# Layer 0 of a four-layer graph network: the signs of the eigenvalue search's polynomials move from GpSimd to ScalarE

## The diff under test

GpSimd's comparison (`>= 0`, minus 0.5, which gives -0.5 or 0.5) is replaced by ScalarE's sign function with a bias of 1e-30 (which gives -1 or 1). The product of two neighbouring signs is then 1 or -1 in place of 0.25 or -0.25, so the factor that joins the counts is 0.5 in place of 2.0. GpSimd took the signs as soon as the chunk was ready and the signs before it were compared; ScalarE takes them after `finish` of a fixed step and stream: of the chunks of the first iteration, the first after `(lstm[6], 1)` and the second after `(lstm[0], 1)` of the second iteration; of those of the second iteration, after `(lstm[5], 1)` and `(lstm[9], 0)`.

```diff
-        self.index = t.sb("index", [P, 1])
+        self.index, self.tiny = t.sb("index", [P, 1]), t.sb("tiny", [P, 1])
...
-        pool.wait_ge(self.set_up, 3)
+        G.memset(self.tiny[:], 1e-30).then_inc(self.set_up, 1)
+        pool.wait_ge(self.set_up, 4)
...
-    def take_signs(self, pool, r, q):
+    def take_signs(self, act, r, q):
         number = r * CHUNKS + q
-        pool.wait_ge(self.chunk_ready, number + 1)
+        act.wait_ge(self.chunk_ready, number + 1)
         if number:
-            pool.wait_ge(self.agree_ready, number)
-        self.nc.gpsimd.tensor_scalar(self.sign[:], self.poly[:, q % 2, 1:CHUNK + 2, :], 0.0, 0.5, ALU.is_ge,
-                                     ALU.subtract).then_inc(self.signs_ready, 1)
+            act.wait_ge(self.agree_ready, number)
+        self.nc.scalar.activation(self.sign[:], self.poly[:, q % 2, 1:CHUNK + 2, :], ACT.Sign,
+                                  bias=self.tiny[:]).then_inc(self.signs_ready, 1)
...
-        self.link(dve, r, V.scalar_tensor_tensor(counts, counts, 2.0, b, ALU.mult, ALU.add))
+        self.link(dve, r, V.scalar_tensor_tensor(counts, counts, 0.5, b, ALU.mult, ALU.add))
...
         @block.gpsimd
...
-                for q in range(CHUNKS // 2):
-                    search.take_signs(pool, i // 2, i % 2 * (CHUNKS // 2) + q)
...
         @block.scalar
...
+            signs_beside = ({(lstm[6], 1): 0}, {(lstm[0], 1): 1, (lstm[5], 1): 2, (lstm[9], 0): 3})
...
             act.wait_ge(prepared, 1)
+            act.wait_ge(search.set_up, 4)
...
                         finish(s, i, step)
+                        if (step, s) in signs_beside[i % 2]:
+                            search.take_signs(act, i // 2, signs_beside[i % 2][step, s])
...
-            dve.wait_ge(search.set_up, 3)
+            dve.wait_ge(search.set_up, 4)
```

## What the kernel has to compute

```python
h = jnp.maximum(_layernorm(x, axis=-1), 0.0)
x = x + _L0_gnn_ref(h, adj, ...)     # two graph convolutions, then LSTMs over windows of p = 1..4 nodes
h = jnp.maximum(_layernorm(x, axis=-1), 0.0)
x = x + _L1_gnn_ref(h, adj, ...)     # _, U = eigh(L_norm); U.T @ h, two linear maps, U @ ...
h = jnp.maximum(_layernorm(x, axis=-1), 0.0)
x = x + _L2_gnn_ref(h, adj, ...)
h = jnp.maximum(_layernorm(x, axis=-1), 0.0)
x = x + _L3_gnn_ref(h, adj, adj, ...)
```

## Where the time went without the edit

| what | us |
|---|---|
| time, median of 3 runs | 2171.93 (2171.27 to 2171.97) |
| profiled execution | 2169.31 |
| its span in the trace | 2167.6 |
| TensorE busy in the span | 1852.9 (85%) |
| VectorE | 1345.1 (62%) |
| ScalarE | 1276.4 (59%) |
| GpSimd | 361.5 (17%) |

### One profiled run, no edit

One profiled execution on the slowest core, in us unless ns is written; L12 is line 12 of the kernel. 1 busy time (PEld: TensorE's weight loads), 2 busy tenths in 40 slices (PEclk: granted clock), 3 DMA queues, 4 the chain that ended last, 5 costly groups with the idle time before them and its releaser, 6 DMA issues. The chain is left out here.

```text
span 2167.6 us, 28046 instructions
## 1 busy us (share of the span) xinstructions
PE 1852.9 (85%) x7903; PEld 1275.8 (59%) x7903; DVE 1345.1 (62%) x5400; ACT 1276.4 (59%) x3263; POOL 361.5 (17%) x934
## 2 busy tenths in 40 slices
PE   4777777499899998999999709889687999999999
PEld 3556566457474756566674506556335676676676
DVE  5888888767877887778778776666472122121121
ACT  4666666476666666675656417787664544444542
POOL 3444444310200111110001012122000000000000
PEclk9999999999999999999999959999798999999999
DMA  5000000000000000000000000010140000000000
GB/s 205 1 1 1 1 1 1 1 1 1 1 1 0 1 0 1 1 1 1 1 1 1 1 7 39 40 40 20 52 143 1 20 20 16 15 20 11 20 20 20
DMA packets 14201, 39.42 MB, mean 18 GB/s; under 512 B 2784, under 2 KB 5216, under 8 KB 13664
## 3 DMA queue, kind: packets, MB, share of 16 engines
q1 hardware_dynamic: 14048, 37.65, 4.8%
HBM read 20.86 MB, written 16.78 MB: 17 GB/s over the span
## 5 line engine op out<-in xcount | busy, mean ns | idle before, releaser
L1333 ACT ACTIVATE layer_gates<-layer_bank,layer_weights_gate_bias 128x256 f32<-128x256 f32 (+2 forms) x624 | 333.5, 560 | 165.6 <-PE layer_bank L1276 154.6
L1276 PE MATMUL layer_bank<-layer_state,layer_weights_w_hh 128*128 128x256 f32 (+2 forms) x768 | 272.4, 436 | 0.0
L2044 PE MATMUL layer_bank<-layer_mixed,layer_w 128*128 128x512 f32 x512 | 223.5, 592 | 0.0
L1017 ACT ACTIVATE layer_normed<-network_x,layer_norm_shift,layer_norm_scale 128x128 f32<-128x128 f32 x400 | 164.7, 481 | 86.8 <-DVE layer_norm_shift L1009 86.8
L1274 PE MATMUL layer_bank<-layer_nodes_by_two,layer_weights_w_ih 128*128 128x512 f32 x416 | 200.9, 604 | 17.0 <-DVE layer_nodes_by_two L1414 17.0
L1003 POOL TENSOR_TENSOR layer_norm_scale<-layer_norm_variance,constant_neg_half 128x8 f32<-128x8 f32 x50 | 88.1, 1762 | 621.8 <-DVE layer_norm_variance L998 621.8
L1276 PEld LDWEIGHTS layer_bank<-layer_state,layer_weights_w_hh 128*128 128x128 f32 x768 | 145.3, 189 | 67.3 <-issue 30.6
L2044 PEld LDWEIGHTS layer_bank<-layer_mixed,layer_w 128*128 128x128 f32 x512 | 95.5, 190 | 111.4 <-issue 111.4
L545 POOL TENSOR_SCALAR multisection_signs<-multisection_polynomials 128x1088 f32<-128x1088 f32 x16 | 62.7, 3920 | 575.9 <-DVE multisection_polynomials L600 575.9
L1274 PE MATMUL layer_bank<-layer_nodes_by_four,layer_weights_w_ih 128*128 128x256 f32 x480 | 143.4, 393 | 16.9 <-DVE layer_nodes_by_four L1437 16.2
L320 PE MATMUL reduction_ps_av_rows<-graph_lap,reflectors_columns 128*128 128x127 f32 (+62 forms) x252 | 87.0, 442 | 78.0 <-DVE reflectors_columns L384 78.0
(11 more groups left out here) (371 smaller groups left out, 3957.1 us busy)
## 6 DMA issues: line engine op xcount, KB each, us to landing
x_kept<-network_x SPq DMA_DIRECT2D x16, 512.0 KB, 2.6
network_x<-x_kept SPq DMA_DIRECT2D x16, 512.0 KB, 3.6
result<-network_x SPq DMA_DIRECT2D x32, 256.0 KB, 2.0
layer_weights_w_ih<-in_w_ihT SPq DMA_DIRECT2D x1, 1024.0 KB, 24.3
layer_weights_w_hh<-in_w_hhT SPq DMA_DIRECT2D x1, 1024.0 KB, 25.7
layer_w<-in_l_w SPq DMA_DIRECT2D x1, 512.0 KB, 4.0
layer_w<-in_l_w SPq DMA_DIRECT2D x1, 256.0 KB, 4.0
layer_weights_wg<-in_wg SPq DMA_DIRECT2D x2, 64.0 KB, 24.7
```

The costliest lines, as they stand in the source:

```text
L1017: ins = self.nc.scalar.activation(out[:, b, :], x[:, b, :], ACT.Relu, bias=self.shift[s][:, b:b + 1], scale=self.scale[s][:, b:b + 1])
L1276: mm = MM(out, w_hh[:, p - 1, q * P:(q + 1) * P], state[s][:, 0:columns_of(p)], start=False, stop=True)
L1333: activated[s].done(A(gate[s][:, q, 0:n], gate_bank(s, step, q)[:, 0:n], ACT.Tanh if q == 2 else ACT.Sigmoid, bias=bias[:, k:k + 1]), (i, ...
L2044: mm = MM(to[:], w2[:, k, m * P:(m + 1) * P], T2[s][:, k, :, :], start=(k == 0), stop=(k == 1))
```

## Measured

New time over old: 0.996, so close to no change.

The kernel after takes 2162.66 us (median, 2161.62 to 2163.61); beside it the kernel before took 2171.6 us. The ratio is 0.996 (95% interval 0.9949 to 0.997): 8.9 us faster, 6.5 to 11 us by the interval. The time lies within the predicted range, at its lower end.

A forecast was written before the change was run, and what follows sets the result against it. TensorE, busy 92 to 95 of each 100 us, was taken to bound the kernel where the change acts. 6.2 us won from stalls against 4 us added by signs gave about -2 us, 2170 us, range 2162 to 2178 us.

The forecast's parts named there:

- GpSimd's shorter list: GpSimd's own 16 x 3.92 us leaving its list was claimed worth nothing by itself, since GpSimd has idle time to spare.
- The comparison causes VectorE's 0.77 us: Second rescaling operation on VectorE, 0.994 against 0.224 us: the 0.77 us taken as a wait, 12.3 us over 16 chunks.
- Two of four chunks reach the end, 6.2 us: Of the stalls after a round's four chunks, two were counted as reaching TensorE: 8 x 0.77 = 6.2 us come back.
- 0.5 us of each sign at two of four places passes through, 4 us: ScalarE's signs after (lstm[0], 1) and (lstm[9], 0), other stream's gates directly behind: 0.5 us of each of 8 added, 4 us.
- no change: Whole kernel: about -2 us, 2170 us, the same by the bound of 0.2%; chance 0.42, against faster 0.36, slower 0.22.
- A table load on either side is unlikely: Around each sign function on ScalarE: 1.28 us loads would cost up to 41 us more; held unlikely, line 341 running without one.

## Review

### Why the prediction was right in its range and in the cause of the gain, and wrong in the price of the signs

**The main cause of the 8.9 us.** GpSimd's comparison, which took the signs, held the second of VectorE's small rescaling operations for 0.77 us after each chunk of the eigenvalue search (0.994 us against 0.226 us after the change, in all 16 places: four rounds of four chunks). Behind the first two chunks of each round that delay ended as idle time of TensorE. With the comparison put back beside ScalarE's signs, its result unused, for just these two chunks, the kernel took 2169.9 us against 2162.7 us; TensorE's two waits for the states behind them went back from 13.1 and 4.9 us to 16.1 and 7.9 us. That is 8 x 0.77 = 6.1 us. 1.3 us more came from waits for ordinary states behind the third and the fourth chunk of the last round, which are gone. Together 7.3 us of TensorE's waiting (54.0 us before, 46.7 us after), within the measured interval of 6.5 to 11 us. GpSimd's shorter list is not what gave the time: the only wait for GpSimd that the traces list in layer 0, one of VectorE's at its end (1245 us), was 1.1 us before and 1.2 us after.

**"The comparison causes VectorE's 0.77 us": right.** Put back for all chunks, it made the operation 0.994 us long again in all 16 places. When GpSimd only wrote a constant at the same moments, it stayed at 0.225 us: this GpSimd instruction, which reads nothing, does not hold it. That GpSimd's reading does fits this; the constant left out the arithmetic too and took 1.0 us in place of 3.9, so the reading alone is not shown.

**"Two of four chunks reach the end, 6.2 us": right in size, wrong in place.** The prediction took the last chunk as its example, from the last round, and gave no reason for the number two; that the number came out is luck. The fourth chunk's stall was idle time of TensorE in the last round only (0.78 us). The first and the second chunk count in every round, since VectorE works without a gap from there to the state for which TensorE waits: the stall at 505 us was read as idle time of TensorE at 518.8 us (1.21 us before, 0.43 us after). The start times of the LSTM states in the traces of before and after, compared one by one, show it in the first round: 0.75 us are lost at the first chunk and 0.76 us at the second, and stay lost; the 0.75 us of the third are back at 619 us, 25 us later, and the 0.77 us of the fourth by 641 us.

**"0.5 us of each sign at two of four places passes through, 4 us": this step failed.** It turned 6 us of gain into 2 us and so into "no change", the outcome that the prediction held likeliest, at 2170 us. With ScalarE taking the sign of one column in place of 1088, 0.91 us shorter in 16 places, the kernel took 2162.0 us against 2162.7 us: ScalarE's new 19 us cost nothing that is resolved, some 0.2 us by the starts of the LSTM states. TensorE's wait for ScalarE's gates was 1.0 us before and 1.1 us after. The wrong step reasoned that gates stand directly behind the sign; what decides is whether TensorE runs out of work before they are done, and ScalarE's waits for TensorE in this stage (154.6 us for gates alone, before) said that it mostly doesn't. Of the 6.7 us by which the sum missed, 4 are this term and 1.3 the waits of the last round; the rest is not placed. The measured time lies 0.7 us above the range's lower end, for which no sum was given, so that the range held is in part luck.

**But free isn't cheap.** With every sign taken twice the kernel took 2180.9 us, 18.2 us more than after the change (14.1 us with the differences in TensorE's mean clock taken out by a line fitted through all executions, "at equal clock"), of 19 us added. And with the comparison put back for the third chunk too, the stall of 0.77 us and the sign together cost what neither costs alone: TensorE then waits 0.48 us for ScalarE's gates behind that sign in each of the first three rounds. So the price of the stall depends on which kernel it is put into: for all chunks 9.9 us at equal clock beside the signs, 8.4 us without them.

**"A table load on either side is unlikely": right.** The kernel after has the same three table loads as before (at 21.5, 23.4 and 453.1 us, 1.28 us each), none beside a sign function that stands between sigmoid and tanh (517 to 1219 us).

**What stays open.** The difference at equal clock between before and after (8.4 us, 0.9 either way) is about 1 us more than TensorE's waits explain (7.3 us). In the two traces the LSTM states bear the waits out: the kernel before is 0.74 us ahead of the one after at layer 0's first state and 6.72 us behind at its last, 7.5 us lost, with six falls of TensorE's clock in each. Where the other 1 us would be is not shown.

### What to carry to other kernels

An instruction whose time is far above that of its twin of the same shape (0.99 against 0.23 us) may be held by another engine; look at which one started just before it, and follow the lost time to the wait of the engine that bounds the stage, which can be 13 us later. Work given to an engine that waits for the bottleneck is free only until its room at that place is used: test it by taking the work away, since doubling it measures the second helping. And read which places count from a round in the middle, not from the last one, where the work beside it is missing.

### What the hardware showed that was not expected

GpSimd's comparison is 3.92 us long in the trace, but it held VectorE for 0.77 us only, and only one instruction: the next one, with two inputs in SBUF too, took its 0.225 us while GpSimd's had 2.7 us to go (506.40 us against 509.09 us in the kernel before). The Trainium skill, "SBUF — State Buffer", section "Who interferes with whom", says that a VectorE instruction with two SBUF inputs contends with a GpSimd instruction that reads SBUF and not with one that only writes it; 0.994 us beside the comparison and 0.225 us beside the fill with a constant agree. The Trainium skill, "SBUF — State Buffer", section "SBUF: two separate sides", says that whoever starts first keeps the ports for its whole instruction. Here VectorE's operation began 0.20 us after GpSimd's (505.37 and 505.17 us) and was held for 0.77 us, so the hold was over about 1.0 us into GpSimd's 3.92 us, a quarter of it; this is an estimate from these rows, and the measurement decides.

GpSimd's fill with a constant held what the comparison did not: VectorE's operation with one input, the fourth of the rescaling, took 0.300 us in place of 0.195 us and ended at 506.49 us, 0.04 us after the fill (505.44 to 506.45 us). In the kernel before the same operation started at 506.66 us, with 2.4 us of the comparison to go, and took its 0.195 us.

TensorE's clock fell from 2.4 to 1.2 GHz for about 3.5 us here and there in layer 0 (six times in the trace of each of the two kernels), not at the same places in every profiled execution. In the kernel before TensorE was idle for 2.92 us and then ran at full clock (granted 1.00 from 566 to 570 us); in the kernel after it was idle for 2.91 us at the same step of the same iteration and soon ran at half (granted 0.64 and 0.51; timeline of TensorE of before, then of after, then two stretches of 2 us of after with the granted clock third from the end):

```profile
566.26 2.84 PE L1274 MATMUL layer_bank<-layer_nodes_by_two,layer_weights_w_ih 128*128 128x512 f32 x6 [2.92 <-DVE layer_nodes_by_two L1414]
```

```profile
565.45 4.45 PE L1273 MATMUL layer_bank<-layer_nodes_by_two,layer_weights_w_ih 128*128 128x512 f32 x6 [2.91 <-DVE layer_nodes_by_two L1418]
```

```profile
566.00:568.00 2.00, 2.00 (x5) 0.73 (x4) 1.77 (x7) 1.97 (x3) 0.00 (x0) 0.64 0.00 0
568.00:570.00 2.00, 2.00 (x5) 0.97 (x4) 1.02 (x4) 0.78 (x3) 0.00 (x0) 0.51 0.00 0
```

The six matmuls took 4.45 us in place of 2.84 us, so one fall costs 1.6 us, a fifth of this change's whole gain. That is why single executions could not be compared, and why the waits of TensorE and the level at equal clock had to be.
